# A chunked delta rule: decay logarithms by a scan on VectorE over broadcast rows instead of triangular products, key scaling on GpSimd

## The diff under test

The transposed `g` rows (8 x 128) are stored to device memory and read back as one row broadcast over all 128 partitions (512 KB). A scan over 8 x 128 elements per partition, `max(previous + g, restart)`, restarts at the diagonal of each head and gives the sums directly; the entries before it start at -30000. Exp on ScalarE reads the scan's output. The triangular matmuls and the scaled columns are gone, and so is one of the three small matmuls of sums beside the queries. The key transposes move from 9 to 10 turns ahead and the early gather from 10 to 11. The factor of the keys `exk` is read from the last column of the decays, and `kd` is multiplied on GpSimd instead of VectorE. The lead-in of the loop is 13 turns instead of 12.

```diff
-    E, G, M, L = 9, 10, 1, 2
+    E, F, G, M, L = 9, 10, 11, 1, 2
...
 # SyncE
+                def store_decays(w):
...
+                    sp.wait_ge(*SF.after(w.at(F), "gT"))
...
+                    sp.dma_start(d["decays"][w.buf(F, 2)], gT[:, w.buf(F, 2)]).then_inc(grow_out, 16)
+
+                def spread_decays(w):
+                    sp.wait_ge(*VD.after(w.at(F - 1), "span"))
...
+                    sp.wait_ge(grow_out, w.at(F).of(16, 16))
...
+                    sp.dma_start(flat(gg), d["decays"][w.buf(F, 2)].rearrange("h i -> (h i)").partition_broadcast(P)).then_inc(gg_in, 16)
...
                     if w.begun(L):
                         load_blocks(w)
+                    if w.begun(F):
+                        spread_decays(w)
                     if w.begun():
                         store(w)
 # GpSimd
+                def scaled_keys(w):
+                    p, b = w.at(L), w.buf(L, 2)
+                    pool.wait_ge(*VL.after(p, "exk"))
...
+                    nc.gpsimd.tensor_tensor(heads(kd[:, b]), heads(xk[:, b, 0:DIM]), over_c(exk[:, b]), ALU.mult).then_inc(*GL.done("kd"))
...
                     if w.begun(L):
                         gather_late(w)
+                        scaled_keys(w)
 # VectorE
-                    nc.vector.tensor_tensor(heads(kd[:, b]), heads(xk[:, b, 0:DIM]), over_c(exk[:, b]), ALU.mult).then_inc(*VL.done("kd"))
+
+                def spans(w):
+                    dve.wait_ge(gg_in, w.at(F).of(16, 16))
+                    dve.wait_ge(*SE.after(w.at(E), "dec1"))
+                    nc.vector.tensor_tensor_scan(flat(span), flat(gg), flat(restart), -30000.0, ALU.add, ALU.max).then_inc(*VD.done("span"))
...
                     if w.begun(L):
                         query_grams(w)
+                    if w.begun(F):
+                        spans(w)
 # ScalarE
-                    for n in range(2):
-                        for q in range(4):
-                            col = KEY_G + 2 * q + n
-                            last = nc.scalar.activation(gb[:, 4 * n + q], k["at_or_after"][:], ACT.Copy, scale=xe[:, b, col:col + 1])
...
+                    nc.scalar.copy(gT[:, w.buf(F, 2), 1:P], e_[0][0:H, 1:P]).then_inc(*SF.done("gT"))
...
+                    nc.scalar.copy(lb[:, w.buf(F, 2)], xe[:, w.buf(F, 2), KEY_LB:KEY_G]).then_inc(*SF.done("lb"))
...
-                        last = nc.scalar.activation(dec[:, w.buf(E, NB), 4 * n + q], quads(e_[n][:])[:, q], ACT.Exp, bias=xe[:, b, col:col + 1])
+                        last = nc.scalar.activation(dec[:, w.buf(E, NB), 4 * n + q], span[:, h], ACT.Exp, bias=lb[:, b, h:h + 1])
 # TensorE
+                    nc.tensor.transpose(e_[0][0:H, 0:P], xe[:, b, KEY_G:KEY_W], ident).then_inc(*TF.done("g"))
...
-                def differences(w, n):
-                    pe.wait_ge(*SE.after(w.at(E), f"gb{n}" if n == 0 else "kT"))
...
-                    nc.tensor.matmul(e_[n][:], k["before"][:], half(gb, n), start=True, stop=False)
-                    nc.tensor.matmul(quads(e_[n][:]), k["identb"][:], over_h(k["hide"][:], 4), start=False, stop=True).then_inc(*TE.done(f"diff{n}"))
...
-                    for j, ones in enumerate(("at_or_after", "before", "ones")):
+                    for j, ones in enumerate(("at_or_after", "ones")):
...
                 def update(w):
                     b = w.buf(0, 2)
                     pe.wait_ge(*SC.after(w.at(), "d"))
+                    pe.wait_ge(*GL.after(w.at(), "kd"))
...
-                    if w.begun(E):
+                    if w.begun(F):
                         keys(w)
-                        differences(w, 0)
...
-                    if w.begun(E):
-                        differences(w, 1)
```

More of the change, by code:

```diff
@@ L38 @@
 VAL_W = 2 * DIM
-LOOK = 12
+LOOK = 13
 class Steps:
@@ L144, in constants @@
         "after": m.sb("after", [P, P]),
-        "hide": m.sb("hide", [P, P], BF16),
         "ones": m.sb("ones", [P, P]),
@@ L167, in _ @@
             nc.gpsimd.memset(k["minus_half"][:], -0.5)
-            nc.gpsimd.memset(k["hide"][:], 0.0)
             then(nc.gpsimd.memset(k["zeros"][:], 0.0))
@@ L173, in _ @@
             nc.gpsimd.affine_select(out=k["after"][:], in_=k["after"][:], pattern=row, compare_op=ALU.is_gt, fill=0.0, base=0, channel_multiplier=-1)
-            nc.gpsimd.affine_select(out=k["hide"][:], in_=k["hide"][:], pattern=row, compare_op=ALU.is_ge, fill=-30000.0, base=0, channel_multiplier=-1)
             nc.gpsimd.iota(k["dump"][:], [[0, 1]], base=N, channel_multiplier=1, allow_small_or_imprecise_dtypes=True)
@@ L1158, in delta_rule @@
         xv = m.sb("xv", [P, 2, VAL_W])
-        gb = m.sb("gb", [P, H, P])
+        gT = m.sb("gT", [H, 2, P])
+        gg = m.sb("gg", [P, H, P])
+        restart = m.sb("restart", [P, H, P])
+        span = m.sb("span", [P, H, P])
+        lb = m.sb("lb", [P, 2, H])
         kT = m.sb("kT", [P, NK, 4, P])
@@ L1164, in delta_rule @@
         pm = m.sb("pm", [P, 2, H, P])
-        ex = m.sb("ex", [P, 2, 3 * H])
+        ex = m.sb("ex", [P, 2, 2 * H])
         exk = m.sb("exk", [P, 2, H])
@@ L1192, in delta_rule @@
         out = m.moves("out")
+        cleared = m.sem("cleared")
+        grow_out = m.sem("grow_out")
+        gg_in = m.sem("gg_in")
         within_out = m.sem("within_out")
@@ L1198, in delta_rule @@
         ROWS = range(1, TR - 1)
-        TE = m.steps("pe_early", "k diff0 diff1 kk", 16)
-        SE = m.steps("act_early", "gb0 gb1 kT dec0 dec1", 16)
+        TF = m.steps("pe_turned", "g k", 16)
+        SF = m.steps("act_turned", "gT kT lb", 16)
+        VD = m.steps("dve_spans", "span", 16)
+        TE = m.steps("pe_early", "kk", 16)
+        SE = m.steps("act_early", "dec0 dec1", 16)
         VE = m.steps("dve_early", "b0 b1", 16)
@@ L1208, in delta_rule @@
         SL = m.steps("act_late", "q ex", 16)
-        VL = m.steps("dve_late", "exk gselA gselB kd pm0 pm1", 16)
+        VL = m.steps("dve_late", "exk gselA gselB pm0 pm1", 16)
+        GL = m.steps("pool_late", "kd", 16)
         TC = m.steps("pe_chain", "kq d s o", 16)
@@ L1296, in load_blocks @@
                         sp.dma_start(U[rows_of(blk), b, :, rows_of(blk)], d["invT"][odd, w.buf(L, 4), :, blk].rearrange("h j i -> j h i")).then_inc(*u_in.done(b))
+                def store_decays(w):
+                    if w.begun(F - 2):
+                        sp.wait_ge(*VD.after(w.at(F - 2), "span"))
+                        held(sp, passed_sp)
+                    sp.wait_ge(*SF.after(w.at(F), "gT"))
+                    held(sp, passed_sp)
+                    sp.dma_start(d["decays"][w.buf(F, 2)], gT[:, w.buf(F, 2)]).then_inc(grow_out, 16)
+                def spread_decays(w):
+                    sp.wait_ge(*VD.after(w.at(F - 1), "span"))
+                    held(sp, passed_sp)
+                    sp.wait_ge(grow_out, w.at(F).of(16, 16))
+                    held(sp, passed_sp)
+                    sp.dma_start(flat(gg), d["decays"][w.buf(F, 2)].rearrange("h i -> (h i)").partition_broadcast(P)).then_inc(gg_in, 16)
                 def store(w):
@@ L1305, in turn @@
                         store_within(w)
+                    if w.begun(F):
+                        store_decays(w)
                     if w.t % 4 == 2 and w.begun(2):
@@ L1338, in gather_early @@
                     pool.wait_ge(*idx_e_in.after(w.at(G, 2), b))
-                    pool.wait_ge(*TE.after(w.at(G - 2), "k"))
-                    pool.wait_ge(*SE.after(w.at(G - 2), "dec1"))
+                    pool.wait_ge(*TF.after(w.at(G - 2), "k"))
+                    pool.wait_ge(*SF.after(w.at(G - 2), "lb"))
                     held(pool, passed_pool)
@@ L1347, in gather_late @@
                     pool.wait_ge(*VC.after(w.at(L - 2), "r"))
+                    pool.wait_ge(*GL.after(w.at(L - 2), "kd"))
                     held(pool, passed_pool)
@@ L1350, in gather_late @@
                     nc.gpsimd.indirect_dma_start(out=xk[:, b], out_offset=None, in_=d["keys"][:, :], in_offset=bass.IndirectOffsetOnAxis(ap=idx_l[:, b], axis=0)).then_inc(*xl_in.done(b))
+                def scaled_keys(w):
+                    p, b = w.at(L), w.buf(L, 2)
+                    pool.wait_ge(*VL.after(p, "exk"))
+                    if w.begun():
+                        pool.wait_ge(*TC.after(w.at(), "s"))
+                    held(pool, passed_pool)
+                    nc.gpsimd.tensor_tensor(heads(kd[:, b]), heads(xk[:, b, 0:DIM]), over_c(exk[:, b]), ALU.mult).then_inc(*GL.done("kd"))
                 def turn(w):
@@ L1356, in turn @@
                         gather_late(w)
+                        scaled_keys(w)
+                give_credit(pool, GL)
+                nc.gpsimd.memset(gT[:, :, 0:1], -30000.0)
+                nc.gpsimd.memset(restart[:], 0.0).then_inc(cleared, 1)
+                pool.wait_ge(cleared, 1)
+                nc.gpsimd.affine_select(out=restart[:], in_=restart[:], pattern=[[0, H], [1, P]], compare_op=ALU.is_equal, fill=-FAR, base=0, channel_multiplier=-1)
```

(64 more changed lines are left out.)

## The computation

```python
def step(S, x):
    qt, kt, vt, bt, gt = x
    S = S * jnp.exp(gt)[..., None, None]
    kv = jnp.einsum('bhk,ebhkv->ebhv', kt, S)
    delta = (vt[None] - kv) * bt[..., None]
    S = S + kt[None, :, :, :, None] * delta[..., None, :]
    ot = jnp.einsum('bhk,ebhkv->ebhv', qt * scale, S)
    return (S, ot)
S0 = jnp.zeros((E, Bs, H, DK, DV), jnp.float32)
_, o = jax.lax.scan(step, S0, xs)
```

## Baseline

| what | value |
|---|---|
| time, median of 3 (lowest, highest) | 8450.32 us (8405.88 to 8461.27) |
| profiled execution: its time, its span | 8444.15 us, 8442.5 us |
| the 160 turns that advance the state | about 4700 to 7710 us of the span |
| busy in that stretch of 3010 us: PE, DVE, ACT, POOL | 2789.0, 1877.0, 1653.4, 461.5 us |
| granted TensorE clock there | 0.89 of full speed |
| DMA engines there | 0.43 busy, 113 GB/s |

### One profiled run, no edit

The page is one execution under the profiler, slowest core; times in us unless marked ns, Lnnn a source line. Parts: engine busy times, 40 slices in busy tenths (PEclk is TensorE's granted clock), DMA queues, the critical chain, the costliest instruction groups (busy, mean ns, idle before and its releaser), DMA issues. The chain is left out here.

```text
span 8442.5 us, 148727 instructions
## 1 busy us (share of the span) xinstructions
PE 5861.1 (69%) x47770; PEld 3953.6 (47%) x47770; DVE 3928.7 (47%) x9219; ACT 2452.1 (29%) x5779; POOL 2328.2 (28%) x2600
## 2 busy tenths in 40 slices
PE   8894333233246899999101899999999999997666
PEld 3442222222222444444000778777777777775222
DVE  5553222222234444444300566655666666665444
ACT  1110000000001333333001555555555555553111
POOL 2222111111111344444254111111111111113776
PEclk9996555555569999999655799888888998998888
DMA  4442111111124333333100444444444444444444
GB/s 122 122 124 65 41 39 38 41 39 38 41 76 153 134 128 128 128 126 126 27 1 15 106 112 121 109 113 113 110 108 114 118 117 110 112 114 122 148 149 139
DMA packets 923871, 820.58 MB, mean 97 GB/s; under 512 B 674197, under 2 KB 674325, under 8 KB 923301
## 3 DMA queue, kind: packets, MB, share of 16 engines
q1 hardware_dynamic: 742693, 427.96, 17.3%
q0 software_dynamic: 170208, 364.67, 15.1%
q10 hardware_dynamic: 10400, 20.48, 0.6%
HBM read 476.35 MB, written 335.88 MB: 96 GB/s over the span
## 5 line engine op out<-in xcount | busy, mean ns | idle before, releaser
L969 PE MATMUL tokens_p_w<-tokens_w,tokens_xT 128*125 128x512 f32 x2560 | 1135.6, 597 | 0.0
L498 PE MATMUL edges_p_e<-all_ident,edges_e 125*125 125x125 f32 x1280 | 293.6, 422 | 913.0 <-DVE edges_e L444 913.0
L498 PEld LDWEIGHTS edges_p_e<-all_ident,edges_e 125*125 125x125 f32 x1280 | 272.5, 327 | 977.6 <-DVE edges_e L444 977.6
L1349 POOL DMA_INDIRECT delta_xv<-values,delta_idx_l x162 | 158.3, 977 | 2064.8 <-DVE delta_s L1396 2064.2
L969 PEld LDWEIGHTS tokens_p_w<-tokens_w,tokens_xT 128*125 128x125 f32 x2560 | 469.6, 188 | 544.2 <-issue 544.2
L1473 ACT ACTIVATE delta_gb<-all_at_or_after,delta_xe 128x128 f32<-128x128 f32 x1360 | 415.9, 392 | 498.6 <-DMA delta_xe<-keys,delta_idx_e 498.6
L1572 PE MATMUL delta_e<-all_ident,delta_xe 128*128 128x128 f32 x676 | 125.4, 314 | 576.7 <-DMA delta_xe<-keys,delta_idx_e 464.8
L479 ACT ACTIVATE edges_pay<-edges_diff 125x8 f32<-125x8 f32 x80 | 16.7, 208 | 1730.1 <-DVE edges_diff L455 1730.1
L1426 DVE TENSOR_TENSOR delta_bm<-delta_e,delta_dec 128x512 f32<-128x512 f32 x338 | 216.7, 683 | 559.1 <-PE delta_e L1585 550.3
L1487 ACT ACTIVATE delta_dec<-delta_e,delta_xe 128x128 f32<-128x128 f32 x1352 | 385.2, 368 | 244.5 <-PE delta_e L1580 244.4
L1384 DVE TENSOR_TENSOR delta_lane_x<-delta_lane_x,delta_lane_p 128x30 f32<-128x30 f32 (+2 forms) x1230 | 408.8, 332 | 42.8
(11 more groups left out here) (275 smaller groups left out, 12753.0 us busy)
## 6 DMA issues: line engine op xcount, KB each, us to landing
o<-delta_o SPq DMA_DIRECT2D x160, 256.0 KB, 2.1
values<-tokens_row SPq DMA_DIRECT2D x80, 500.0 KB
within<-delta_bm SPq DMA_DIRECT2D x672, 32.0 KB, 1.7
delta_lane_a<-within SPq DMA_DIRECT2D x42, 512.0 KB
inv<-delta_lane_x SPq DMA_DIRECT2D x41, 512.0 KB, 2.7
invT<-delta_lane_t SPq DMA_DIRECT2D x41, 512.0 KB, 3.5
state<-nodes_row POOLq DMA_DIRECT2D x80, 261.7 KB, 3.7
delta_U<-invT SPq DMA_DIRECT2D x648, 32.0 KB, 3.8
```

The costliest lines, as they stand in the source:

```text
L498: last = nc.tensor.matmul(p_e[0:TP, g, h * TP:(h + 1) * TP], e[:, 4 * g + h:4 * g + h + 1].to_broadcast([TP, TP]), k["ident"][0:TP, 0:TP], ...
L969: last = nc.tensor.matmul(p_w[j][b][0:TP, :], xT[:, b, c], w[:, j, c], start=c == 0, stop=c == KC - 1)
```

## Expected

It took turns with inverses as VectorE-bound, others as bound by the path r, gathers, queries, grams, masks, next r; 3.5 us per four turns, 40 times, gave about 140 us, taken as 130: 8580 us, 8 in 10 between 8420 and 8700.

## Measured

Slower: a run takes 8.7% more time than it did.

The kernel with the change takes 9170.05 us (9131.59 to 9179.69) against 8431.15 us of the kernel before on the same chip: ratio 1.0866, 95% interval 1.0812 to 1.0921. The profiled execution has a span of 9158.9 us, 716 us more than before. The whole loss lies in the 160 turns of the delta rule: the instruction of VectorE that makes r (`delta_r<-delta_c,delta_ex`, here r1) comes once a turn, and r1 follows r1 after 23.39 us on average instead of 18.92 us. 4.47 us times 159 intervals is 711 us.

What follows compares the result with a forecast made beforehand.

Steps and rivals of the forecast that it cites:

- The forecast's slower side: Whole kernel: slower by over 1%, chance 0.60; about 140 us from the delta rule's turns, taken as 130.
- triangular products on TensorE: Delta rule, a turn without inverses: their leaving TensorE lies beside its wait for xk; the scan still costs +1.9 us.
- turn without inverses: Two of every four delta-rule turns, without 32-row inverses on VectorE: scan's net effect +1.9 us in one, -0.2 us in the other.
- the product whose removal was credited with 2.02 us: Other turn without inverses: it stood with its mask between solve and update; removal about pays for the scan, -0.2 us.
- The duration of the scan: VectorE, 1024 elements at about 1.05 ns, counted as two passes: about 2.2 us; the faster side had 1.2 us.
- Its net cost: The scan's net per four turns: 1.5 and 0.3 us with inverses, 1.9 and -0.2 us without; sum 3.5 us.
- the key scaling left VectorE: kd, 0.69 us, removed from a VectorE-bound turn with inverses, net +1.5 us; in a turn without inverses it lies in idle time.
- shorter work on TensorE: Shortens idle time in one turn with inverses (+0.3 us net); in one without, removing 2.02 us and its mask gives -0.2 us.

Runs made afterwards that it cites:

- short scan: The changed kernel with the scan cut to the first head's 128 elements, constants in place of the other seven heads' exponents: 8704.37 us, 1.038 times the kernel before.

## Afterwards

### Why the prediction was wrong

The side was right (slower), the size was not: about 130 us were forecast, with a range up to 8700 us, and the loss is 739 us. The forecast's slower side rested on the scan alone. Two things make it up. The table gives the ratio to the kernel before on the same chip.

| | long scan (2.28 us) | short scan (0.41 us) |
|---|---|---|
| without the 512-column products | 1.0866 (the change) | 1.038 (one execution) |
| with them, their results unused | 1.0453 | 0.9977 |

The profiled executions of these kernels show where the time of a turn goes. From the first r1 (the instruction that makes r, once a turn) to the last, 159 turns:

| kernel | us a turn | TensorE busy | TensorE idle | granted clock (1.00 is 2.4 GHz) |
|---|---|---|---|---|
| before | 18.92 | 17.53 | 1.39 | 0.89 |
| the change | 23.39 | 21.57 | 1.82 | 0.60 |
| the change, short scan | 20.78 | 19.27 | 1.51 | 0.68 |
| the change, 512-column products put back | 21.20 | 18.50 | 2.70 | 0.84 |
| short scan, 512-column products put back | 18.52 | 16.98 | 1.54 | 0.91 |

- The main cause is these two together: the scan on VectorE, and TensorE's clock without the products. Read down the columns of the first table, the missing products cost 4.1 and 4.0 points of a per cent; read along its rows, the scan costs 4.8 in either row (1.0866 - 1.038 and 1.0453 - 0.9977). Together they leave nothing to explain in sum: with both undone the ratio is 0.9977. As one of the four cells is a single execution, the last digit of these differences is uncertain. Of the 4.47 us that a turn became longer, 4.04 us are TensorE busy for longer with fewer instructions, at a granted clock of 0.60 instead of 0.89, and 0.43 us are TensorE idle.

- The step that failed most: the triangular products on TensorE were taken to lie beside the waits, so that their removal could only help or do nothing. Taking them out cost about 4%, some 340 us, through the granted clock, which the prediction did not put into its sum. It fell from 0.89 to 0.60 in the delta rule with the change; with constants multiplied in their place, and nothing else altered, it was 0.84 and the kernel 8783 us, although TensorE did more. In the change TensorE's busy time alone, 21.57 us a turn, is longer than a whole turn of before. The profile before had shown the price: one turn without inverses took 15.30 us at a clock of 1.00, another 26.74 us at 0.52. The prediction's own rows stood at both levels: the product whose removal was credited with 2.02 us ran at 0.50, and the same product one turn later, at 1.00, took 1.08 us:

```profile
6052.86 1.08 PE L1579 MATMUL delta_e<-delta_gb,all_before 128*128 128x512 f32 x2
```

- The duration of the scan was right: 2.2 us estimated, 2.28 us measured. The Trainium skill, "DVE: opcode table, instruction layouts, handler registers and perf-mode slots", section "6. Datapath and trigger behaviour", says that the built-in scan runs at half throughput. The traces agree: 2282 ns for 1024 elements and 414 ns for 128 make 2.08 ns an element, against about 1 ns of the elementwise instructions (0.41 us for 256, 0.68 us for 512).

- Its net cost was mis-sized: of four scans of 2.2 us, 3.5 us were left in four turns, after taking off 0.69 us where the key scaling left VectorE and up to 2.4 us in a turn for shorter work on TensorE. Measured were 4.8 points of 8431 us, about 400 us, 2.5 us a turn, 10 us in four, for a scan shortened by 1.87 us. VectorE has the scan between the masks and the next r1 in every turn, and TensorE, which runs in program order, waits there for r before the solve in most turns. The waits of TensorE from 4800 to 7600 us (total us, times, longest) show it, first in the kernel with the change, then with the scan alone cut to 0.41 us:

```profile
PE delta_c L1700 <- DVE delta_r L1437: 208.6, 108, 2.5
...
PE delta_c L1702 <- DVE delta_r L1439: 90.0, 114, 2.0
```

  and the same pair with the products back:

```profile
PE delta_c L1710 <- DVE delta_r L1441: 204.2, 124, 2.8
...
PE delta_c L1712 <- DVE delta_r L1443: 40.5, 56, 0.9
```

  The wait is not the whole price, and without the products it is the smaller part. By the second table, cutting the scan took 2.61 us off a turn without the products, 2.30 us of it busy time of TensorE (clock 0.60 to 0.68) and 0.31 us idle time; with them 2.68 us, 1.52 us busy (0.84 to 0.91) and 1.16 us idle. That the scan brings the clock down by itself shows in the kernel before with only a scan added: its clock fell from 0.89 to 0.84, and it took 8838.68 us, 5.2% more. The credits for the shorter work on TensorE did not come: with the short scan in both, TensorE was busy 19.27 us a turn without the products and 16.98 us with them.

- That the broadcast, GpSimd's multiplication of 1.04 us and the deeper lead were put at nothing came out in sum: with scan and products undone the kernel with all of them was level with the one before. Whether a gain of one hides a cost of another is not shown. In the change the scan waited for its broadcast row 6 times in 170, 464.9 us in all, and not once from 4800 to 7600 us.

What stays open is what exactly the chip counts when it grants the clock, and so how the scan lowers it. The runs show which work was in the turns and which clock was granted, not the rule; smaller or differently shaped products as ballast were not tried.

### What to carry to other kernels

Before work is taken off TensorE because it lies beside the path, look at the granted clock of the stretch and at what the same turn costs at either level: if turns at both levels are in the trace, their difference shows what is at stake (here 11.4 us in a turn, of which the change lost 4.5 on average), and it belongs into the sum as a rival. A new instruction on an engine that closes a loop (masks, then r, then solve) is to be charged in full in every turn, and what it does to TensorE's clock comes on top: here 1.87 us of scan were worth 2.5 us. Shorter work on another engine is no credit until it is shown that the turn ends earlier by it. When two causes are mixed, undoing each alone and both together tells their shares, and whether a third one is left. The split of a turn into busy and idle time of TensorE then tells a wait from a slower clock, which the list of waits alone does not.

### What the runs showed of the hardware

- TensorE can be busy without a gap and stay at the lower level: in the kernel with the change three turns in a row of 23.9 us have it busy 23.9 us each, granted 0.50.

- A scan on VectorE and work on GpSimd can hold each other up, and in the rows below it is the one that began later that becomes longer. In the kernel with constants multiplied in place of the products and the scan ahead of the masks, the scan took 3.03 us in the median instead of 2.28 us, and the issue of a gather on GpSimd 2.79 us instead of 0.98 us. The instructions by tile (shortest, median, longest in ns), with the scan ahead of the masks:

```profile
L1469 DVE TENSOR_TENSOR_SCAN delta_span<-delta_gg,delta_restart x170: 2283/3027/3119, 4614.0 to 8197.5; 128x1024 f32<-128x1024 f32 x170
...
L1371 POOL DMA_INDIRECT delta_xe<-keys,delta_idx_e x171: 944/2786/2802, 4603.5 to 8178.0; - x171
```

and with the scan at the end of the turn:

```profile
L1469 DVE TENSOR_TENSOR_SCAN delta_span<-delta_gg,delta_restart x170: 2277/2279/2291, 4571.8 to 8066.4; 128x1024 f32<-128x1024 f32 x170
...
L1371 POOL DMA_INDIRECT delta_xe<-keys,delta_idx_e x171: 944/977/2025, 4561.5 to 8042.7; - x171
```

  Single turns with the scan ahead of the masks tell what held up what. A scan that began while GpSimd multiplied the keys (`kd`) took 3.03 us, with no gather beside it:

```profile
6223.85 1.04 POOL L1388 TENSOR_TENSOR delta_kd<-delta_xk,delta_exk 128x512 f32<-128x512 f32 x1 [12.69 <-DVE delta_gsel L1464]
6224.01 3.03 DVE L1469 TENSOR_TENSOR_SCAN delta_span<-delta_gg,delta_restart 128x1024 f32<-128x1024 f32 x1
6227.46 0.97 POOL L1371 DMA_INDIRECT delta_xe<-keys,delta_idx_e  x1 [2.56 <-issue]
```

  A multiplication of the keys that began during a scan was itself the longer, 2.94 us:

```profile
4750.76 2.29 DVE L1469 TENSOR_TENSOR_SCAN delta_span<-delta_gg,delta_restart 128x1024 f32<-128x1024 f32 x1
4750.95 2.94 POOL L1388 TENSOR_TENSOR delta_kd<-delta_xk,delta_exk 128x512 f32<-128x512 f32 x1 [9.03 <-DVE delta_gsel L1464]
```

  A gather's issue that began during a scan took 2.80 us, and the scan kept its 2.29 us:

```profile
5411.68 2.29 DVE L1469 TENSOR_TENSOR_SCAN delta_span<-delta_gg,delta_restart 128x1024 f32<-128x1024 f32 x1 [0.79 <-DMA delta_gg<-decays]
5411.96 2.80 POOL L1371 DMA_INDIRECT delta_xe<-keys,delta_idx_e  x1 [0.33 <-issue]
```

  The other way round it did not hold: scans that began within a gather's issue, with no multiplication beside them, took 2.29 us as well. So the longer scans go with the multiplication of the keys, and not with the gather.
